# Causal attention scores, two heads of a step as paired 64-row products into two neighbouring PSUM banks

**Profile.** The page is one execution under the profiler, slowest core; times in us unless marked ns, Lnnn a source line. Parts: engine busy times, 40 slices in busy tenths (PEclk is TensorE's granted clock), DMA queues, the critical chain, the costliest instruction groups (busy, mean ns, idle before and its releaser), DMA issues.

```text
span 4327.2 us, 99674 instructions
## 1 busy us (share of the span) xinstructions
PE 3723.6 (86%) x30756; PEld 2360.9 (55%) x30756; DVE 3614.5 (84%) x10322; ACT 2843.9 (66%) x4652; POOL 1930.9 (45%) x2326
## 2 busy tenths in 40 slices
PE   1688988989889898888999898898989989889886
PEld 0345555555555555555555555555555555555553
DVE  6668888888888888888888888888888888888875
ACT  2356666766667666666767676676666777676663
POOL 2324444444444444444444444444444444444423
PEclk9789999999999999999999999999999999999997
DMA  1111111111111111111111111111111111111110
GB/s 35 30 31 32 31 33 40 39 39 25 40 24 39 40 39 32 31 31 34 39 39 39 26 39 24 40 39 39 26 37 25 39 39 40 33 32 34 24 37 9
DMA packets 140813, 145.43 MB, mean 34 GB/s; under 512 B 22880, under 2 KB 123616, under 8 KB 140256
## 3 DMA queue, kind: packets, MB, share of 16 engines
q1 hardware_dynamic: 140256, 138.55, 14.5%
HBM read 87.10 MB, written 50.33 MB: 32 GB/s over the span
## 4 chain that ended last, share of the span: by engine, by line
PE 62%; DVE 12%; issue 11%; ACT 9%; POOL 4%; DMA 1%; DVEq 1%; ACTq 0%; SPq 0%; POOLq 0%
PE mix L675 12%; PE pv_bank L658 7%; PE mix L539 7%; PE g_bank L539 5%; PE s_bank L539 4%; PE s_bank L559 4%; PE s_bank L577 4%; PE trb L594 3%; PE tra L594 2%; PE g_bank L577 2%; PE u_bank L559 2%; PE u_bank L539 2%; ACT hT L789 2%; DVE s_max L997 2%; PE s_bank L578 1%
## 5 line engine op out<-in xcount | busy, mean ns | idle before, releaser
L997 DVE TENSOR_REDUCE s_max<-s_bank 128x1 f32<-128x256 f32 (+3 forms) x1280 | 559.2, 470 | 103.8 <-PE s_bank L560 98.6
L675 PE MATMUL mix<-wd_p,hT 128*128 128x256 f16 (+1 forms) x4608 | 633.3, 279 | 6.4 <-ACT hT L789 3.4
L483 POOL TENSOR_TENSOR rstd<-mean_var,cst 128x1 f32<-128x1 f32 x384 | 146.7, 382 | 1033.6 <-DVE mean_var L1099 887.6
L784 ACT ACTIVATE probs<-s_bank,cst 128x512 f32<-128x512 f32 x768 | 533.4, 695 | 102.3 <-PE s_bank L578 99.7
L675 PEld LDWEIGHTS mix<-wd_p,hT 128*128 128x128 f16 (+1 forms) x4608 | 415.3, 99 | 146.4 <-issue 60.4
L997 DVE TENSOR_REDUCE s_max<-u_bank 128x1 f32<-128x128 f32 (+2 forms) x768 | 368.6, 508 | 147.1 <-PE u_bank L560 146.6
L502 POOL TENSOR_TENSOR h_scaled<-h,h_rec 128x704 f32<-128x704 f32 x256 | 354.7, 1386 | 272.5 <-DVE h_rec L1062 271.8
L559 PE MATMUL s_bank<-k_rows,q_rows 66*128 66x256 f16 (+3 forms) x1280 | 349.2, 314 | 127.7 <-DVE h L1011 69.6
L490 POOL TENSOR_TENSOR h_parts<-h_q,h_mul_hi 128x704 f16<-128x704 f16 x256 | 364.1, 1422 | 203.6 <-DVE h_mul_lo L1130 203.6
L490 POOL TENSOR_TENSOR z_parts<-z_q,z_mul_hi 128x256 f16<-128x256 f16 x256 | 157.5, 615 | 576.1 <-DVE z_mul_lo L1047 576.1
L658 PE MATMUL pv_bank<-probs,v_aug 128*32 128x512 f32 (+3 forms) x4096 | 386.1, 449 | 32.2 <-issue 32.2
(11 more groups left out here) (199 smaller groups left out, 9995.6 us busy)
## 6 DMA issues: line engine op xcount, KB each, us to landing
q_rows<-bounce SPq DMA_DIRECT2D x256, 128.0 KB, 3.7
k_rows<-bounce SPq DMA_DIRECT2D x256, 128.0 KB, 3.7
x_in<-in_L_attn_x_dram SPq DMA_DIRECT2D x128, 128.0 KB, 2.0
bounce<-q_parts SPq DMA_DIRECT2D x64, 256.0 KB, 2.1
bounce<-k_parts SPq DMA_DIRECT2D x64, 256.0 KB, 2.1
out_dram<-y_out SPq DMA_DIRECT2D x128, 128.0 KB, 2.3
q_rows<-m_hi SPq DMA_DIRECT2D x256, 2.0 KB
q_rows<-m_lo SPq DMA_DIRECT2D x256, 2.0 KB
```

The costliest lines, as they stand in the source:

```text
L675: last = pe.matmul(mix[:, 0:D], hT[0:f_rows[c], n % 2, c, a, :], wd_p[0:f_rows[c], c, b, :], start=(c == 0 and p == 0), stop=(c == KF - 1 ...
L784: act.activation(probs[:, q % 4, u, :], (s2_bank, g_bank)[u % 2][:, :], ACT.Exp, scale=score_mul).then_inc(exp_done, 1)
L997: last = dve.tensor_reduce(s_max[:, n % 2, TILES * a + i:TILES * a + i + 1], (s1_bank, u_bank)[u % 2][:, at:at + (i + 1) * P], X_AXIS, ALU ...
```

**Timings so far.**

| | before |
|---|---|
| time, median of 3 runs | 4328.86 us |
| span of the profiled execution | 4327.2 us |
| TensorE matmuls busy | 3723.6 us (86%) |
| VectorE busy | 3614.5 us (84%) |
| ScalarE busy | 2843.9 us (66%) |
| GpSimd busy | 1930.9 us (45%) |
| mean granted TensorE clock | 0.940 of full speed |
| VectorE waiting for S1 scores (`s_bank`, `u_bank`) | 98.6 us, 146.6 us |
| TensorE waiting for the DMA of `k_rows`, with weight loads | 85.8 us |

**Reference program.**

```python
x = x + 0.5 * ffn(layernorm(x))      # x: 32 x 512 x 256
x = x + attn(layernorm(x))           # 16 heads of 16, causal
x = x + 0.5 * ffn(layernorm(x))      # same FFN weights

def attn(x):
    Q, K, V = heads(x @ W_Q), heads(x @ W_K), heads(x @ W_V)
    scores = einsum('bhqd,bhkd->bhqk', Q, K) / 16 ** 0.5 + causal_mask   # 512 x 512 a head
    return einsum('bhqk,bhkd->bhqd', softmax(scores), V) merged @ W_o

def ffn(x):                          # 256 -> 704 -> 256, block-16 FP4 (E2M1) quantize-dequantize
    return fp4_linear(silu(fp4_linear(x, w_gate)) * fp4_linear(x, w_up), w_down)
```

**Change tried.** The two heads of a step lie on partitions 0 to 63 and 64 to 127 of `q_rows` and `k_rows`. Each head uses 48 rows (50 by key): the stack of low parts times low parts is left out. A unit now holds the same query or key tiles of both heads, one head in each of two neighbouring banks, so a pass has three units in place of five, each written into the same pair of banks. The causal mask of each tile, one 128-row product before, is two 64-row products, one on each half of the rows. VectorE reduces both heads of a tile in one instruction, and ScalarE takes the exponential of a unit of both heads in one. The stacks go out in six DMAs in place of four, the maxima in four in place of two. The orders of TensorE, ScalarE and VectorE are rearranged for three units.

```diff
-S1_UNITS = [[(0, 3, 0)], [(0, 0, 0), (0, 2, 128)], [(0, 1, 0), (1, 1, 256)], [(1, 3, 0)], [(1, 0, 0), (1, 2, 128)]]
-S2_UNITS = [[(0, 0, 0)], [(0, 1, 0), (0, 3, 384)], [(0, 2, 0), (1, 2, 256)], [(1, 0, 0)], [(1, 1, 0), (1, 3, 384)]]
+S1_UNITS = [[(3, 0)], [(0, 0), (2, 128)], [(1, 0)]]
+S2_UNITS = [[(0, 0)], [(1, 0), (3, 384)], [(2, 0)]]
+UNITS = 3
+PROBS_AT = (0, 512, 1024, 896)
+UNIT_AT = (0, 512, 1024)
+UNIT_WIDTH = (512, 512, 256)
...
-    KR = 4 * DH + 4
+    KS, KR = 3 * DH, 3 * DH + 2
+    HALF = P // 2
...
-        g_bank = psum("g_bank", [P, 512])
-        u_bank = psum("u_bank", [P, 512])
...
-        s1_bank = psum("s1_bank", [P, 512])
-        s2_bank = psum("s2_bank", [P, 512])
+        s1_pair = psum("s1_pair", [P, 2, 512])
+        s2_pair = psum("s2_pair", [P, 2, 512])
+        s1_bank, u_bank = s1_pair[:, 0, :], s1_pair[:, 1, :]
+        s2_bank, g_bank = s2_pair[:, 0, :], s2_pair[:, 1, :]
...
-                for r, part in enumerate(((0, 0, 1, 1), (0, 1, 0, 1))[a]):
-                    sp.dma_start((q_rows, k_rows)[a][DH * r:DH * (r + 1), 8 * half:8 * half + 8, :],
-                                 bounce[a, half].rearrange("(h d) l t -> l d h t", d=DH)[part]).then_inc(stacked[half], 16)
+                for e in range(2):
+                    for r, part in enumerate(((0, 0, 1), (0, 1, 0))[a]):
+                        at = HALF * e + DH * r
+                        sp.dma_start((q_rows, k_rows)[a][at:at + DH, 4 * half:4 * half + 4, :],
+                                     bounce[a, half].rearrange("(h e d) l t -> e l d h t", e=2, d=DH)[e, part]).then_inc(stacked[half], 16)
...
             def s1_unit(st, u):
 
                 q = (st.s - 1) % 8
-                bank = (s1_bank, u_bank)[u % 2]
+
+                pe.wait_ge(s1_max, (st.n("S1") * UNITS + u).value)
                 if u == 0:
-
-                    pe.wait_ge(s1_max, (st.n("S1") * 5).value)
                     pe.wait_ge(h_done, (st.so_far("C") * NCH).value)
-                elif u >= 2:
-
-                    pe.wait_ge(s1_max, (st.n("S1") * 5 + (u - 1)).value)
-                for a, i, at in S1_UNITS[u]:
-                    hd = 2 * q + a
+                for i, at in S1_UNITS[u]:
                     keys = (i + 1) * P
-                    pe.matmul(bank[:, at:at + keys], q_rows[0:66, hd, i * P:(i + 1) * P], k_rows[0:66, hd, 0:keys], start=True, stop=False)
-                    last = pe.matmul(bank[:, at + i * P:at + keys], ident_bf[:, :], mask_q[:, :], start=False, stop=True)
+                    for e in range(2):
+                        rows = slice(HALF * e, HALF * e + KS)
+                        pe.matmul(s1_pair[:, e, at:at + keys], q_rows[rows, q, i * P:(i + 1) * P], k_rows[rows, q, 0:keys], start=True, stop=False)
+                    for h2 in range(2):
+                        for e in range(2):
+                            rows = slice(HALF * e, HALF * (e + 1))
+                            last = pe.matmul(s1_pair[:, e, at + i * P:at + keys], ident_two[rows, h2, :], mask_q[rows, h2, :], start=False, stop=h2 == 1)
                 last.then_inc(s1_full, 1)
...
             def s2_unit(st, u):
...
-                elif u >= 2:
-
-                    pe.wait_ge(exp_done, (st.n("S2") * 5 + (u - 1)).value)
+                pe.wait_ge(exp_done, (st.n("S2") * UNITS + u).value)
...
+                    for e in range(2):
+                        rows = slice(HALF * e, HALF * e + KR)
+                        pe.matmul(s2_pair[:, e, at:at + qs], k_rows[rows, q, jk * P:(jk + 1) * P], q_rows[rows, q, jk * P:SEQ], start=True, stop=False)
...
+                values(st, 1)
                 by_query(st, 1)
-                values(st, 1)
                 by_key(st, 1)
                 values(st, 2)
-                by_query(st, 2)
-                by_key(st, 2)
                 values(st, 3)
-                by_query(st, 3)
                 if st.has("OT"):
...
                     turn_parts(st, "B", "tra", z_parts[:, st.number("B") % 2, :, :], range(KD))
-                by_key(st, 3)
+                by_query(st, 2)
+                by_key(st, 2)
                 down(st, 0, 2)
-                by_query(st, 4)
-                by_key(st, 4)
                 down(st, 2, KF)
                 gate(st, 0)
...
-                act.activation(probs[:, q % 4, u, :], (s2_bank, g_bank)[u % 2][:, :], ACT.Exp, scale=score_mul).then_inc(exp_done, 1)
+                act.activation(probs[:, q % 4, :, UNIT_AT[u]:UNIT_AT[u] + UNIT_WIDTH[u]], s2_pair[:, :, 0:UNIT_WIDTH[u]],
+                               ACT.Exp, scale=score_mul).then_inc(exp_done, 1)
...
-                for a, i, at in S1_UNITS[u]:
-                    last = dve.tensor_reduce(s_max[:, n % 2, TILES * a + i:TILES * a + i + 1],
-                                             (s1_bank, u_bank)[u % 2][:, at:at + (i + 1) * P], X_AXIS, ALU.max)
+                for i, at in S1_UNITS[u]:
+                    last = dve.tensor_reduce(s_max[:, n % 2, :, i], s1_pair[:, :, at:at + (i + 1) * P], X_AXIS, ALU.max)
                 last.then_inc(s1_max, 1)
```

More of the change, by code:

```diff
@@ L279, in macaron_kernel @@
         k_parts = sb("k_parts", [P, 2, SEQ], F16)
-        q_rows = sb("q_rows", [KR, HEADS, SEQ], F16)
-        k_rows = sb("k_rows", [KR, HEADS, SEQ], F16)
+        q_rows = sb("q_rows", [P, HEADS // 2, SEQ], F16)
+        k_rows = sb("k_rows", [P, HEADS // 2, SEQ], F16)
         v_aug = sb("v_aug", [P, 2, TILES, HEADS, VW])
-        s_max = sb("s_max", [P, 2, 2 * TILES])
+        s_max = sb("s_max", [P, 2, 2, TILES])
         m_hi = sb("m_hi", [2 * TILES, P], F16)
         m_lo = sb("m_lo", [2 * TILES, P], F16)
-        probs = sb("probs", [P, 4, 5, SEQ])
+        probs = sb("probs", [P, 4, 2, 1280])
         oT_un = sb("oT_un", [P, SEQ])
@@ L298, in macaron_kernel @@
         ident = sb("ident", [P, P])
-        ident_bf = sb("ident_bf", [P, P], BF16)
+        ident_two = sb("ident_two", [P, 2, P], BF16)
         ident_16 = sb("ident_16", [P, P], F16)
-        mask_q = sb("mask_q", [P, P], BF16)
-        mask_k = sb("mask_k", [P, P], BF16)
+        mask_q = sb("mask_q", [P, 2, P], BF16)
+        mask_k = sb("mask_k", [P, 2, P], BF16)
         cst = sb("cst", [P, 32])
@@ L450, in step @@
                     settle()
-                    for r, m in ((66, m_hi), (67, m_lo)):
-                        sp.dma_start(q_rows[r:r + 1, 2 * q:2 * q + 2, :].rearrange("o a (i t) -> o (a i) t", t=P),
-                                     m[:, :]).then_inc(m_rows, 16)
+                    for e in range(2):
+                        for r, m in ((KS, m_hi), (KS + 1, m_lo)):
+                            at = HALF * e + r
+                            sp.dma_start(q_rows[at:at + 1, q, :].rearrange("o (i t) -> o i t", t=P),
+                                         m[TILES * e:TILES * (e + 1), :]).then_inc(m_rows, 16)
                 stack(st, 0, 0)
@@ L463, in _ @@
         def _(pool):
-            blank = [(ident[:, :], 0.0), (ident_bf[:, :], 0.0), (mask_q[:, :], 0.0), (mask_k[:, :], 0.0), (eps, 1e-5),
-                     (neg_half, -0.5), (q_rows[64:KR, :, :], 0.0), (k_rows[64:KR, :, :], 256.0), (h_parts[:, :, :, :], 0.0), (ident_16[:, :], 0.0),
+            blank = [(ident[:, :], 0.0), (ident_two[:, :, :], 0.0), (mask_q[:, :, :], 0.0), (mask_k[:, :, :], 0.0), (eps, 1e-5),
+                     (neg_half, -0.5), (k_rows[32:HALF, :, :], 256.0), (k_rows[HALF + 32:P, :, :], 256.0), (h_parts[:, :, :, :], 0.0), (ident_16[:, :], 0.0),
                      (v_aug[:, :, :, :, :], 0.0), (v_aug[:, :, :, :, DH:DH + 1], 1.0)]
@@ L469, in _ @@
                 pool.wait_ge(made, n + 1)
[L471 to L474, removed]
+            shapes = [(ident[:, :], ALU.not_equal, 1.0, -1, 1, 0), (ident_16[:, :], ALU.not_equal, 1.0, -1, 1, 0)]
+            for e in range(2):
+                for u in range(2):
+                    rows = slice(HALF * e, HALF * (e + 1))
+                    shapes += [(ident_two[rows, u, :], ALU.not_equal, 1.0, -1, 1, HALF * u), (mask_q[rows, u, :], ALU.is_ge, -1e30, -1, 1, HALF * u),
+                               (mask_k[rows, u, :], ALU.is_ge, -1e30, 1, -1, -HALF * u)]
+            for n, (ap, compare, fill, along, across, base) in enumerate(shapes):
+                pool.affine_select(out=ap, in_=ap, compare_op=compare, fill=fill, base=base,
                                    pattern=[[along, P]], channel_multiplier=across).then_inc(drawn, 1)
@@ L522, in _ @@
         def _(pe):
-            pe.wait_ge(drawn, 5)
+            pe.wait_ge(drawn, 14)
             pe.wait_ge(w_all, 1)
@@ L565, in s2_unit @@
                 q = (st.s - 2) % 8
-                bank = (s2_bank, g_bank)[u % 2]
+                pe.wait_ge(exp_done, (st.n("S2") * UNITS + u).value)
                 if u == 0:
-                    pe.wait_ge(exp_done, (st.n("S2") * 5).value)
                     pe.wait_ge(silu_done, (st.so_far("C") * NCH).value)
-                elif u >= 2:
```

(46 more changed lines are left out.)

**Estimate beforehand.** It took three engines near balance over some 256 steps as the bound, TensorE carrying most of the last-ending chain. TensorE-led gains minus ScalarE-led losses and DMA cost netted some 0.1 us a step, 30 us faster: 4300 us, range 4190 to 4430.

**Effect.** Run time went up by 3.9%.

The kernel with the change took 4496.35 us (median of three runs, 4486.25 to 4508.64) against 4328.86 us: a ratio of 1.0392, 95% interval 1.0364 to 1.0420. It is slower by 3.9%, outside the range of the prediction and on the other side of no change.

What follows compares the result with a forecast made beforehand.

Steps and rivals of the forecast that it cites:

- the halves of a pair run side by side: On TensorE, paired score products would overlap, taking 1.1 us from every step, at most 280 us in all.
- what VectorE and ScalarE save: Per step, VectorE's four reductions for eight save 0.6 us; ScalarE's three exponentials for five save perhaps 0.4 us.
- the delay of h_abs: On ScalarE, h_abs behind all three exponentials starts 0.5 to 1 us later in ScalarE-led steps, which lose about 0.25 us.
- steps led by TensorE gain 0.8 us: Steps that TensorE leads, say three of eight, were to gain about 0.8 us each.
- the DMA term: Four more DMA issues for stacks and maxima, some 1 us once per batch item at the k_rows wait: 0.1 us a step.
- The absorption: About half a microsecond of later VectorE waiting was to absorb part of the delay of h_abs.
- The sum: Over the whole loop, TensorE-led gains less ScalarE-led losses and DMA cost: net some 0.1 us a step, 30 us faster.
- The strongest rival: Single pair makes TensorE, ScalarE, VectorE take turns; h_abs and loop end 0.4 us later each step: 4430 us; slower, chance 0.38.

**Why the prediction was wrong.**

**The main cause: VectorE and ScalarE work in program order, and the longer reads of the new score units stand ahead of the operations that the next engine waits for.** In each step VectorE makes a reciprocal (h_rec), GpSimd multiplies by it (h_scaled), ScalarE takes magnitudes (h_abs) and VectorE goes on from them (h_lift). With the change both ways into h_abs end later. VectorE takes the maxima of the second S1 unit before h_rec, so h_scaled ends 8.01 us into the step instead of 6.11; ScalarE takes all three exponentials before h_abs. So h_abs starts at 8.31 us instead of 7.15, h_lift at 9.25 instead of 8.28, and a step is 0.68 us longer (means of some 95 steps). Times 256 steps that is 174 us; 167.5 us were measured. Taking the maxima of the second unit out of the way of h_rec gave back 70 us (4426.14 us); moving h_abs ahead of the last exponential on ScalarE as well gave back 101 us (4395.13 us) and put h_lift at 8.13 us. The second move alone gave back nothing (4507.23 us), because h_abs then waited for h_scaled in 239 of 256 steps: two paths of nearly equal length ended at h_abs, and both had to be shortened.

**Why these reads hold up more than before.** On VectorE's side h_rec starts 1.8 us later (means of 245 steps of each trace). The maxima of the first unit take 1.22 us instead of 0.68, those of the second 1.29 instead of 0.75, and VectorE waits 1.12 us instead of 0.43 for the second unit's scores. That wait is seldom the single pair of banks: TensorE began the second unit within 0.25 us of VectorE's last read of the first in 40 of 256 steps only, and on average 1.4 us after it. It was at other work, some of which the change itself put there (`values(st, 1)` now stands ahead of the second unit). No run puts that order back, so its share is not shown. On ScalarE's side it is the single pair: the last S2 unit begins within 0.25 us of the end of the second exponential in 231 of 256 steps, so the third exponential, and h_abs behind it, comes late.

**Right: that the halves of a pair run side by side.** A pair of 256-column products took 0.11 to 0.12 us, as one did before. The Trainium skill (TensorEngine Tiling (Array Packing), Key Properties) says that different tiles can load weights and multiply in parallel; these rows agree.

**Right in kind, too large in size: what VectorE and ScalarE save.** The reductions of a step take 3.28 us by their means where they took 3.87 us, the 0.6 us foreseen; an exponential over 1,024 columns takes 1.12 us, so two of these and one of 0.69 us save 0.57 us a step where 0.4 us was guessed. But VectorE's busy time fell by 75 us and ScalarE's by 61 us, 0.29 and 0.24 us a step. The records of neighbouring operations overlap (in one step of the changed kernel a reduction starts 0.09 us before the one ahead of it ends), so a sum of durations overstates what an operation less is worth.

**Wrong: where the delay of h_abs comes from, and how much of it there is.** This is the step that failed. The prediction put h_abs 0.5 to 1 us later, only in steps that ScalarE leads, and only because of the exponentials, and let this cost 0.25 us in those steps. It is 1.16 us on the average of the steps read, and VectorE now waits for h_abs in all 256 steps, before in 41. One of the two reasons was not seen at all: VectorE's program order. GpSimd's wait for h_rec rose from 271.8 to 579.3 us in total. The prediction counted four reductions less and did not follow which later operation stands behind which reduction.

**Wrong: that steps led by TensorE gain 0.8 us.** TensorE's busy time fell by 85 us in all, 0.33 us a step, and the saved time became waiting: its share of the chain that ended last went from 62% to 28%. The change from whole-row to half-row products cost time as well. In one step of the changed kernel, four 128-column transposes ahead of a pair took 0.32 us from start to start, where four in a step of the kernel before took 0.22 us, and four half-row mask products took 0.21 us ahead of a down product and 0.12 us ahead of another pair, so about 0.1 us at each change of shape. The whole traces say the same: from the last transpose to the score product behind it 0.152 us (median of 226) instead of 0.056, from the last mask product to the down product 0.146 us instead of 0.058. The changed program has five such changes a step that the kernel before has not; at 0.09 us each that is an estimated 0.45 us of the 1.1 us that the pairs were to save. The Trainium skill (TensorEngine Tiling (Array Packing), Key Properties) says that changing the tiling mode drains TensorE. These gaps agree; what they cost the whole run was not measured by a run of its own.

**Too small: the DMA term.** It was put at 0.1 us a step, with no row behind its price, as four more issues once per batch item in the steps that wait for k_rows. In fact the maxima take four DMAs instead of two in every step, and the stacks 24 instead of 16 per batch item. With both orders moved, sending two small DMAs a step instead of four (the low part of the maxima left out) took the kernel from 4395.13 to 4341.44 us, 54 us or 0.21 us a step. The wait that shrank is not for k_rows but for the rows of maxima (49.2 us for the last of four DMAs, 10.1 us for the last of two): each takes about 0.6 us to issue, they can stand in the queue behind the six DMAs of a stack, and the first by-key product waits for the last of them.

**The absorption was there and did not suffice.** About half a microsecond of waiting on VectorE (for m_hi) was to take up part of the delay. h_lift came 0.97 us later and the step became 0.68 us longer, so 0.3 us was absorbed.

**The sum.** Taken with ScalarE leading the other five of eight steps, its own terms come to 0.04 us a step, 11 us, and not to 0.1 us and 30 us; beside the delay that it left out this matters little.

**The strongest rival came nearest.** The prediction named, as the way to a slower kernel, that the single pair makes the three engines take turns in every step and h_abs ends later each time; it gave 0.4 us a step and 4430 us, and 0.68 us came. That h_abs and with it the loop end later was right; that the pair is the reason holds on ScalarE's side, and on VectorE's side in few steps. The score products' own waits on TensorE for a bank to be read rose by 35 us only. That turns alone can cost this much shows in the kernel before: with its five units of one bank made to wait for the unit just ahead, it took 4772.04 us, 10.4% more. That run has two more turns a pass and its delay runs over TensorE and ScalarE, so it shows the price of a turn and not the sum of the change.

**What stays open.** After both moves 70 us were left (4395.13 us against about 4326). Moving six down products ahead of the last score units, which wait for their turn, took off 39 us (4356.37 us), and the smaller number of DMAs 54 us. The two were not tried together, and they add up to more than is left, so how far they overlap is not known; nor was a run made in which the pairs have a second pair of banks, since all eight banks are in use. TensorE's clock also has a part that no run separates: the mean granted clock was 0.940 before and 0.917 with the change. With two levels, full and half, that is about 520 and 746 us at the lower one, and if TensorE had set the pace in all of the added 226 us, they would have cost up to 113 us (an estimate from these two clocks and spans). It is not what the first move gave back, which came at about the same clock (0.915).

**What to carry to other kernels.**

Before fusing reads into longer ones, list for each engine what stands behind each read in its program order, and take everything that another engine waits for out from behind it. When two buffers become one wide one, count the turns too, not only the instructions: a unit can't be written until the last is read. Where two paths end at the same instruction, shortening one can show nothing (here 0 us for one, 70 us for the other, 101 us for both); test them together before one is cleared.

**What the runs showed of the hardware.**

TensorE's clock fell after waits. In the kernel with both orders, in a step behind a stack of k_rows, TensorE waited 2.54 us for k_rows and 1.40 us for the rows of m_lo; during these waits (first two stretches) and after them (stretch, its length, busy us and counts of TensorE, weight loads, VectorE, ScalarE and GpSimd, granted clock, DMA share, GB/s):

```profile
2109.80:2112.30 2.50, 0.04 (x1) 0.00 (x0) 2.06 (x7) 0.46 (x2) 1.89 (x3) 1.00 0.51 157
2112.30:2115.00 2.70, 1.28 (x18) 0.89 (x18) 2.58 (x6) 1.70 (x2) 0.51 (x1) 1.00 0.01 2
2115.70:2118.60 2.90, 2.90 (x20) 1.81 (x18) 1.00 (x4) 2.51 (x3) 2.11 (x3) 0.51 0.00 0
2118.60:2121.30 2.70, 2.43 (x44) 1.76 (x40) 1.66 (x3) 1.70 (x4) 0.00 (x0) 1.00 0.00 0
```

The clock granted in the third stretch is 0.51, the lower of the two levels (1.2 in place of 2.4 GHz), and the twelve V products in it took 2.74 us where they took 1.47 us in a step of the kernel before at a granted clock of 1.00. Over the whole execution the mean granted clock is 0.940 before, 0.917 with the change and 0.934 with both orders and two row DMAs. In this step the waits of TensorE were paid a second time, since the work behind them ran at the lower level.
